# Attention, router and experts on one core: a later copy of weighted values, a router one chunk deeper, and rows kept in slot order

## What was changed

In attention the copy of the weighted values moves to the start of the third group of a unit, and the first products into that bank are both made in the second half of that group. A table of rows by slot is cleared there, in 16 transfers. In the router normalising moves from VectorE to ScalarE, residual and statistics run two chunks ahead instead of one, and each row, with the token's number in it, is scattered to its slot by GpSimd; the store in token order and the table of token numbers are gone. The experts stage loads rows of a pair as one plain transfer and reads the token numbers out of them; both gate-and-up products come ahead of the next pair's transposes, and the down products alternate between the two experts of the pair.

```diff
@@ phase_b: SyncE, GpSimd
+                def clear_slots(quad):
+                    n = SLOTS // QUADS
+                    dst = dram["slot_rows"][bass.ds(quad * n, n)].rearrange("(n p) r -> p n r", p=P)
+                    sp.dma_start(dst, empty[:].to_broadcast([P, n // P, ROW])).then_inc(slots_out, 16)
...
+                        if lu % 4 == 2:
+                            clear_slots(step * 2 + q)
@@ phase_b: TensorE
-                            if n >= LAG * QUAD:
-                                weigh(step, n - LAG * QUAD, at, half)
-                            elif not first:
-                                weigh(step - 1, TILES + n - LAG * QUAD, PLACES[0], half)
+                            halves = (0, 1) if k == LAG and half else () if k == LAG else (half,)
+                            for part in halves:
+                                if n >= LAG * QUAD:
+                                    weigh(step, n - LAG * QUAD, at, part)
+                                elif not first:
+                                    weigh(step - 1, TILES + n - LAG * QUAD, PLACES[0], part)
@@ phase_b: ScalarE
-                        if k == 1 and j == 2:
+                        if k == LAG and j == 0:
                             if lu:
                                 copy_weighted(step, lu - 1)
@@ phase_c: SyncE, chunk
-                    sp.dma_start(dram["rows"][bass.ds(row, CH)].rearrange("(t p) n -> p t n", p=P), rows[:, k]).then_inc(rows_out[k], 16)
                     sp.dma_start(out[bass.ds(row, CH)].rearrange("(t p) n -> p t n", p=P), rows[:, k, :, DM:2 * DM]).then_inc(rows_out[k], 16)
@@ phase_c: GpSimd, chunk
-                    pool.wait_ge(token_in[k], b * 16 + 16)
-                    pool.wait_ge(slot_ok, after(b, k))
                     if not (last and k + 2 >= CPB):
                         root(*nxt(b, k, 2))
+                    pool.wait_ge(base_ok, after(b, k))
+                    pool.wait_ge(gate_ok, after(b, k))
+                    pool.wait_ge(token_ok, after(b, k))
+                    pool.wait_ge(slot_ok, after(b, k))
                     if not (last and k + 3 >= CPB):
                         add_bias(*nxt(b, k, 3))
                     for t in range(CT):
                         pool.indirect_dma_start(
-                            dram["slot_token"], bass.IndirectOffsetOnAxis(ap=slot[:, k, t:t + 1], axis=0),
-                            token_no[:, k, t:t + 1], None, bounds_check=SLOTS - 1, oob_is_err=False).then_inc(scattered[k], 16)
+                            dram["slot_rows"], bass.IndirectOffsetOnAxis(ap=slot[:, k, t:t + 1], axis=0),
+                            rows[:, k, t, :], None, bounds_check=SLOTS - 1, oob_is_err=False).then_inc(scattered[k], 16)
@@ phase_c: TensorE, chunk
-                    logits(b, k)
-                    if not (last and k + 2 >= CPB):
-                        project(*nxt(b, k, 2))
+                    more = not (last and k == CPB - 1)
+                    if more:
+                        transpose(*nxt(b, k))
                     count(b, k)
-                    if not (last and k == CPB - 1):
-                        transpose(*nxt(b, k))
+                    if more:
+                        logits(*nxt(b, k))
+                    if not (last and k + 3 >= CPB):
+                        project(*nxt(b, k, 3))
@@ phase_c: ScalarE
+                def normalise(b, k):
+                    act.wait_ge(shift_ok, after(b, k))
+
+                    act.wait_ge(rows_out[k], b * 16)
+                    act.wait_ge(scattered[k], b * (16 * CT))
+                    for t in range(CT):
+                        act.activation(rows[:, k, t, 0:DM], resid[:, k % 2, t, :], ACT.Identity, bias=shift[:, k % 2, t:t + 1],
+                                       scale=rstd[:, k % 2, t:t + 1]).then_inc(norm_ok, 1)
+
                 def chunk(b, k, last):
+                    if not (last and k == CPB - 1):
+                        copy_t(*nxt(b, k))
                     act.wait_ge(below_ok, after(b, k))
                     act.activation(expd[:, k % 2], below_top[:, k % 2], ACT.Exp).then_inc(exp_ok, 1)
-                    if not (last and k == CPB - 1):
-                        copy_t(*nxt(b, k))
-
+                    if not (last and k + 2 >= CPB):
+                        normalise(*nxt(b, k, 2))
@@ phase_c: VectorE, chunk
-                    more = not (last and k == CPB - 1)
-                    n = nxt(b, k)
+                    more = not (last and k + 2 >= CPB)
+                    n = nxt(b, k, 2)
+                    top_logit(b, k)
+                    compare(b, k)
+                    mark(b, k)
+                    choose(b, k)
+                    one_hot(b, k)
                     if more:
                         residual(*n)
-                    top_logit(b, k)
-                    if more:
                         row_stats(*n)
-                    compare(b, k)
-                    if more:
                         dve.wait_ge(stats_raw, after(*n, CT))
-                    mark(b, k)
+                    gate(b, k)
                     if more:
                         row_moments(*n)
-                    choose(b, k)
-                    one_hot(b, k)
-                    gate(b, k)
-                    if more:
-                        normalise(*n)
                     counts(b, k)
-                    if more:
-                        base(*n)
                     own(b, k)
                     slots(b, k)
+                    if not (last and k == CPB - 1):
+                        base(*nxt(b, k))
@@ phase_d: SyncE
+                def load_rows(s, k):
+                    src = dram["slot_rows"][bass.ds(s * (RING * PS) + k * PS, PS)].rearrange("(p b) r -> p b r", b=NB)
+                    sp.dma_start(rows[:, k], src).then_inc(rows_in[k], 16)
@@ phase_d: TensorE
-                    for e in range(2):
-                        pe.wait_ge(hidden_ok, s * (4 * RING) + 4 * k + 2 * e + 2)
-                        for f in range(FF // P):
+                    pe.wait_ge(hidden_ok, s * (4 * RING) + 4 * k + 4)
+                    for f in range(FF // P):
+                        for e in range(2):
                             mm = pe.matmul(ps_y[n % 2][e * HALF:(e + 1) * HALF, 0:DM], hidden[:, k % 2, e, f, i * HALF:(i + 1) * HALF],
                                            w_down[:, k, (FF // P) * e + f, :], start=f == 0, stop=f == FF // P - 1)
...
                     gate_up(s, k, 0)
+                    gate_up(s, k, 1)
                     if not (last and k == RING - 1):
                         transpose(*nxt(s, k))
-                    gate_up(s, k, 1)
@@ phase_d: VectorE
+                def read_tokens(s, k):
+
+                    dve.wait_ge(rows_in[k], s * 16 + 16)
+                    dve.wait_ge(scattered[k % 2], s * (RING // 2 * NB * 16) + (k // 2) * NB * 16)
+                    dve.tensor_copy(tokens[:, k, :], rows[:, k, :, TOKEN_COL]).then_inc(tokens_ok, 1)
```

More of the change, by code:

```diff
@@ L41 @@
 ROW = 2 * DM + 4
+GATE_COL = 2 * DM
+TOKEN_COL = 2 * DM + 1
 def semaphores(nc, ctx):
@@ L519, in phase_b @@
         heads_out = sb("heads_out", [P, 2, CH])
+        empty = sb("empty", [P, 1, ROW])
         ps_m = [ctx.enter_context(nc.psum_tensor(f"ps_m{i}", [P, 2, CH], F32)) for i in range(2)]
@@ L552, in phase_b @@
         heads_out_done = [sem("heads_out_done0"), sem("heads_out_done1")]
+        empty_set = sem("empty_set")
+        slots_out = sem("slots_out")
         KEY_LOADS = 4 * 16
@@ L627, in _ @@
                 max_rows(0, 0)
+                sp.wait_ge(empty_set, 3)
                 def step_of(step, first, last):
@@ L654, in _ @@
                     sp.wait_ge(heads_out_done[i], STEPS * UNITS // 2 * 16)
+                sp.wait_ge(slots_out, QUADS * 16)
             @block.gpsimd
@@ L659, in _ @@
                 pool.memset(zeros[:], 0.0).then_inc(ones_ok, 1)
+                pool.memset(empty[:, :, 0:TOKEN_COL], 0.0).then_inc(empty_set, 1)
+                pool.memset(empty[:, :, TOKEN_COL:TOKEN_COL + 1], float(T)).then_inc(empty_set, 1)
+                pool.memset(empty[:, :, TOKEN_COL + 1:ROW], 0.0).then_inc(empty_set, 1)
                 pool.wait_ge(ones_ok, 2)
@@ L937, in phase_c @@
         expert_no = sb("expert_no", [P, CT, EXPERTS])
[L938 to L939 removed]
+        att_t = sb("att_t", [P, CPB, KD, CH])
         emb = sb("emb_c", [P, CPB, CT, DM])
@@ L949, in phase_c @@
         eps_sb = sb("eps_c", [P, CT])
+        no_mean = sb("no_mean_c", [P, CT])
+        neg_mean = sb("neg_mean_c", [P, 2, CT])
+        shift = sb("shift_c", [P, 2, CT])
         rows = sb("rows_c", [P, CPB, CT, ROW])
@@ L973, in phase_c @@
         cleared = sem("cleared")
-        table_out = sem("table_out")
+        token_ok = sem("token_ok")
         half_set = sem("half_set_c")
         masks_ok = sem("masks_ok")
-        att_in = [sem("att_in0"), sem("att_in1")]
+        att_in = [sem(f"att_in{i}") for i in range(CPB)]
```

(132 more changed lines are left out.)

24 lines of the change are left out of this document (10 added, 14 removed).

## The computation

```python
h = table[ids]                               # 4 x 2048 tokens, 256 wide
# attention on layernorm(h): 16 heads of 16, query and key from latents plus a rotary part
attn = softmax(einsum('bhqd,bhkd->bhqk', query, key) / sqrt(16 + 128 + 128))
h = h + einsum('bhqk,bhkd->bhqd', attn, value) @ Wo + bo
# experts on xt = layernorm(h): 32 experts, the best one for each token, 320 slots an expert
logits = xt @ w_router; probs = softmax(logits)
top1 = argmax(probs); gate = probs[top1]
pos = cumsum(onehot(top1))[token, top1] - 1; accepted = pos < 320
buf[top1 * 320 + pos] = xt                   # accepted tokens only
y = (silu(buf @ w_gate) * (buf @ w_up)) @ w_down
return h + xt + where(accepted, y[slot] * gate, 0)
```

## Where the time went without the edit

| what | value |
| --- | --- |
| median of 3 runs | 3534.08 us (3529.81 to 3535.11) |
| the profiled execution | 3549.16 us, span in the trace 3547.4 us |
| mean granted clock of TensorE | 0.962 |
| busy | PE 3290.1, DVE 2956.7, ACT 2443.5, POOL 656.9 us |

### One profiled run, no edit

How to read it: one execution, slowest core, us unless ns; L and a number is a source line. 1 busy time by engine, 2 the same in 40 slices (tenths; PEclk the granted TensorE clock), 3 DMA queues, 4 the chain that set the end, 5 groups by cost and what they waited for, 6 DMA issues and landing times. The chain is left out here.

```text
span 3547.4 us, 67855 instructions
## 1 busy us (share of the span) xinstructions
PE 3290.1 (93%) x27520; PEld 1410.3 (40%) x27520; DVE 2956.7 (83%) x3192; ACT 2443.5 (69%) x4514; POOL 656.9 (19%) x871
## 2 busy tenths in 40 slices
PE   7995999999999999999999999999999997774998
PEld 3441333333333333333333333333333333563665
DVE  5776899999999999999999999999999992675222
ACT  3440788888888888888888888888888887000211
POOL 7871000000000000000000000000000000455664
PEclk9996899999999999999999999999999999776999
DMA  6885112020212111111203020211211100567553
GB/s 203 268 255 122 36 33 62 14 64 18 62 25 51 36 40 39 42 40 36 62 14 63 19 62 23 52 37 39 39 42 37 39 14 24 175 198 201 172 168 92
DMA packets 239160, 267.60 MB, mean 75 GB/s; under 512 B 50587, under 2 KB 170948, under 8 KB 235496
## 3 DMA queue, kind: packets, MB, share of 16 engines
q1 hardware_dynamic: 223488, 233.77, 25.0%
q0 software_dynamic: 15360, 29.50, 2.9%
HBM read 159.56 MB, written 111.88 MB: 77 GB/s over the span
## 5 line engine op out<-in xcount | busy, mean ns | idle before, releaser
L858 DVE TENSOR_REDUCE max_parts<-ps_m 128x2 f32<-128x1024 f32 x2048 | 2495.1, 1224 | 140.3 <-PE ps_m L714 125.6
L843 ACT ACTIVATE probs<-ps_s 128x512 f32<-128x512 f32 x4096 | 2215.5, 596 | 293.1 <-PE ps_s L745 212.8
L714 PE MATMUL ps_m<-keys,queries 48*128 48x512 f32 x4096 | 1510.6, 454 | 43.8 <-DMA queries<-halves_q 29.5
L745 PE MATMUL ps_s<-queries,keys 51*128 51x512 f32 x4096 | 1507.6, 451 | 40.8 <-ACT probs L843 37.4
L762 PE MATMUL ps_o<-probs,vals 128*32 128x256 f32 x16384 | 1309.5, 391 | 0.0
L745 PEld LDWEIGHTS ps_s<-queries,keys 51*128 51x128 f32 x4096 | 610.2, 185 | 890.6 <-issue 817.7
L714 PEld LDWEIGHTS ps_m<-keys,queries 48*128 48x128 f32 x4096 | 603.8, 187 | 91.4 <-issue 55.8
L762 PEld LDWEIGHTS ps_o<-probs,vals 128*32 128x32 f32 x16384 | 322.8, 108 | 741.3 <-issue 738.1
L678 POOL TENSOR_TENSOR heads_out<-weighted,recip_rows 128x512 f32<-128x512 f32 x64 | 82.2, 1285 | 2252.1 <-DMA recip_rows<-recip_rows_dram 2252.1
L1553 DVE TENSOR_TENSOR hidden<-ps_u,silu 128x320 f32<-128x320 f32 x64 | 31.4, 491 | 149.5 <-PE ps_u L1489 70.4
L1532 ACT ACTIVATE silu<-ps_g 128x320 f32<-128x320 f32 x64 | 28.0, 437 | 165.4 <-PE ps_g L1489 136.4
(11 more groups left out here) (104 smaller groups left out, 1785.2 us busy)
## 6 DMA issues: line engine op xcount, KB each, us to landing
rows<-rows_c SPq DMA_DIRECT2D x16, 1032.0 KB
vext<-val SPq DMA_DIRECT2D x64, 256.0 KB, 4.7
halves_q<-parts SPq DMA_DIRECT2D x64, 256.0 KB
halves_k<-parts SPq DMA_DIRECT2D x64, 256.0 KB
keys<-halves_k SPq DMA_DIRECT2D x32, 512.0 KB
queries<-halves_q SPq DMA_DIRECT2D x128, 128.0 KB
vals<-vext SPq DMA_DIRECT2D x32, 512.0 KB
recip_rows<-recip_rows_dram SPq DMA_DIRECT2D x64, 256.0 KB
```

The costliest lines, as they stand in the source:

```text
L714: mm = pe.matmul(ps_m[m % 2][:, h, :], queries_r[rows, par, qt, p, t * P:(t + 1) * P], keys_r[rows, par, p, c * 512:(c + 1) * 512], start= ...
L745: pe.matmul(ps_s[bank][:], keys_r[rows, par, p, k * P:(k + 1) * P], queries_r[rows, par, qt, p, :], start=True, stop=True).then_inc(scores ...
L843: act.activation(probs[:, n % RING, :], ps_s[bank][:], ACT.Exp, scale=SCALE).then_inc(probs_ok[bank], 1)
L858: dve.tensor_reduce(max_parts[:, lu % 2, :, p, t, c], ps_m[m % 2][:], AX.X, ALU.max).then_inc(maxima_ok[m % 2], 1)
```

## Forecast, written ahead of the run

Three stages in a row: attention bound by TensorE, the router by its busiest engine once its chain overlaps, then experts. Gains of 22 + 38 + 15 = 75 us gave 3459 us, range 3412 to 3500.

## On the chip

New time over old: 0.9668, so faster.

The changed kernel takes 3415.31 us (median of 4 runs, 3413.01 to 3417.39) against 3532.48 us: ratio 0.9668, 95% interval 0.9651 to 0.9685, 117 us less. The profiled execution took 3416.31 us, span 3414.5 us.

The account below looks back on a forecast made before the run.

Parts of the forecast that it names:

- Attention, forecast 22 us: Attention, bound by TensorE: copying weighted values half a group later returns most of 37.4 us idle, less doubled products: 22 us.
- the 37.4 us of TensorE's idle time: Attention: TensorE's idle time while a unit's next score waits for an exponential standing behind the copy of the weighted values.
- Router, forecast 38 us: Router: overlapping the chain with the next chunk saves 3.3 us in 15 chunks, 50 us, less 12: 38 us.
- the 10 us a chunk: Router: chunk time falls from 13.3 to about 10 us, where VectorE, TensorE and the queues were all said to point.
- the 12 us set aside for expert weights and start: Router: expert weights loading in the last four chunks and the longer start take back 12 of 50 us.
- VectorE's 3.40 us of normalising: Router: normalising takes 3.40 us on VectorE; moving it to ScalarE takes 3.4 us a chunk off VectorE's busy time.
- Experts, forecast 10 us: Experts: transposes between last gate-and-up and first down product cover a hand-over through VectorE, about 0.6 us a pair, 10 us.
- Start of the experts, forecast 5 us: Start of experts: rows loaded in slot order spare token load and gather, part of 31.14 us idle: 5 us.
- The rival that would have made the kernel slower: Router and attention: row scatters set chunks over 13.3 us, doubled products starve ScalarE; about 3570 us, chance of slower 0.04.

## Afterwards

### Why the forecast had the right way and too small a size

Main cause: two stages gained, each about as much. In attention the copy of the weighted values no longer holds up ScalarE and with it TensorE: 40 to 50 us by the traces, and with that part alone put into the kernel before it took 3482.81 us, 53 less. In the router the chain from residual to logits runs one chunk deeper with its loads ahead, and VectorE is relieved of normalising: a chunk goes from 12.8 us (13.3 in the profiled execution of before) to 9.2, about 55 us over the stage. The experts' order and the start of the experts give about 10 us each.

The forecast of 3459 us lay 44 us above the measured 3415.31, which is only 3 us inside the stated range of 3412 to 3500. The stages that would gain were named rightly; the two large terms were too small, and that the range still held is luck in part.

- **Attention, forecast 22 us: mechanism right, size wrong.** The forecast took most of the 37.4 us of TensorE's idle time that the trace names for the exponential behind the copy, and took off some for the products made twice in one half group. Both were off. At the copy a half group of the old kernel took 2.27 us (score at 449.74, next half at 452.01) where 1.23 is usual, 1.04 us lost a unit; the wait line recorded 0.53 of it. The new unit loses 0.38 at that place, and units shrink from 41.17 to 40.35 us, or to 40.35 and 40.50 in turn. The doubled products cost nothing visible: with the later copy alone and the products in their old places the kernel took 3487.17 us, with the copy and the doubled products 3482.81.
- **Router, forecast 38 us: right mechanism, three terms off.** The forecast was that overlapping the chain lets the busiest engine bind. The runs agree: with normalising moved to ScalarE alone the kernel took 3529.68 us (ratio 0.9979, 0.9955 to 1.0004), VectorE was busy only 56% and the chain stayed; with the attention output loaded a batch ahead as well a chunk took 11.46 us, VectorE busy 62%; in the deep order 9.2, VectorE busy 97% of a steady stretch. The first term off is the 10 us a chunk, of which more below. The second is the 12 us set aside for expert weights and start, which did not come: the last chunks took 9.03 to 9.12 us and the first logits came 28.6 us after the stage's start instead of 29.6. The third was left out: the change also loads attention output a batch ahead, which the forecast did not name. In the order of before, with normalising on ScalarE, that took a chunk from 12.49 to 11.46 us. The depth without these loads was not run, so its own share stays open.
- **The 10 us a chunk came near by luck.** The forecast said that VectorE, TensorE and the queues all point there. Its own figures, shares of a chunk of 13.3 us, give 9.6 us for TensorE (72.0 of 100), 9.0 for the queues (0.68) and 7.1 for VectorE (78.6 of 100, less 3.40). VectorE, the least of the three, became the one that binds, at 8.9 us of 9.13; TensorE is busy 77.39 of 91.29 us, 7.7 a chunk, at a granted clock of 0.91 instead of 0.76.
- **VectorE's 3.40 us of normalising: read as work, most of it is waiting.** Once, where GpSimd added nothing beside it, the same four instructions took 1.43 us in the trace of before (and once 1.44 in the run with normalising put back on VectorE); the rest is waiting while GpSimd adds the bias (2.35 us). With normalising off VectorE, a later instruction pays: the marking of the chosen expert takes 1.88 us instead of 0.28. So a steady chunk lost only 1.65 us when normalising moved (10.78 with it on VectorE in the deep order, 9.13 without), and the kernel with it on VectorE took 3427.54 us, 12 more. The Trainium skill, page "SBUF — State Buffer", section "Who interferes with whom", states that a VectorE instruction with two SBUF inputs contends with a GpSimd instruction that reads SBUF, that one in a 2-port mode contends with GpSimd too, and that whichever issues first holds the shared port pair for its whole length while the other fully blocks. The marking, which has two SBUF inputs, agrees: started 0.61 us into the addition, it ended 0.14 us after it (3037.70 + 1.88 against 3037.09 + 2.35). That normalising runs in a 2-port mode no run here shows; its 3.42 us beside the addition and 1.43 away from it would fit.
- **Experts, forecast 10 us: right.** A pair goes from 15.56 to 14.84 us, and the stage is 10.5 us shorter than in the kernel with only attention changed. With the old order put back and the row loads kept it took 9.1 us more and the pair was 15.56 again, so it is the order, not the plain loads.
- **Start of the experts, forecast 5 us: twice that.** From the last slot to the first transposes 28.8 us became 18.6: the token load and the five gathers of the first pair both left the path.

The gain lay 42 us over the forecast (117 for 75): by the stages about 18 in attention, 17 in the router, 5 at the start of the experts and 1 in the experts. The forecast also started from a median of 3534.08 us for the kernel before, which is 3532.48 with one run more.

The rival that would have made the kernel slower, row scatters that set a chunk over 13.3 us and doubled products that starve ScalarE by half a microsecond a unit, did not appear in the time. GpSimd was busy 79.37 of 91.29 us, and a chunk of four scatters and its addition fitted in 9.1. ScalarE did wait 0.54 us behind the doubled products, where 0.15 is usual, and the unit was shorter all the same.

### What to carry to other kernels

A small copy in the middle of a saturated engine's feed can cost more than its wait line says, here 1.04 us a unit for 0.53: measure the period of the loop with and without it. Where no engine is full and the loop is still long, follow the chain through one turn. Here, with normalising on ScalarE and the chain in the old order, VectorE was busy 56 to 62%, and that move alone was not told from no change (ratio 0.9979). Before a row's duration is counted as work, look at what runs beside it on GpSimd, and compare with an instance that ran alone (1.43 us for 3.40). Where three engines are said to point at one time, write out each: here they gave 9.6, 9.0 and 7.1 us, and the last one came to bind.

### What the runs showed of the hardware that was not expected

An instruction on VectorE that takes 0.28 us took 1.87 to 2.16 us in the 13 of 16 chunks in which it fell into GpSimd's 2.35 us addition, and four that take 1.43 us took 3.42; the wait is inside the instruction's own busy time and appears in no list of waits. The same attention code settled into periods of 40.35 us, or of 40.35 and 40.50 in turn, in different executions, at a granted clock of 1.00. Of the 9 us between two such executions, 2.3 came from the periods and 6.7 ahead of the first copy, where the granted clock rose later.
